# A fused two-layer MoE and gated-recurrence kernel: a residual update split over two engines, and four places in the orders of three engines

## The chip, the cores and the metric

The kernel runs on one core of a Trainium2 chip. The metric is the device time of one launch in microseconds, the median of the runs shown. The core has a matrix engine (PE), a vector engine (DVE), a scalar engine (ACT), GpSimd (POOL) and SyncE (SP), which issues most DMAs. Each engine works through its own list of instructions in order, and the engines wait for each other on semaphores.

## The reference

x has 4 sequences of 512 tokens of 128 values (2048 tokens). Three layers follow each other: half a mixture-of-experts FFN, a gated recurrence, and the FFN again with the same weights.

```python
x = x + 0.5 * ffn(layernorm(x))          # top-1 of 8 experts, 128 -> 512 -> 128
x = x + attn(layernorm(x))
x = x + 0.5 * ffn(layernorm(x))

def attn(u):                             # u is the layer-normed x
    xn = layernorm(u, ln_g, ln_b)
    x_t = xn @ W_up_l.T + b_up_l;  r_t = xn @ W_up_r.T + b_up_r
    x_c = silu(conv4(x_t))
    x_skip, q, k = x_c @ W_skip.T + b_skip, x_c @ W_q.T + b_q, x_c @ W_k.T + b_k
    v, o = x_t @ W_v.T + b_v, sigmoid(x_t @ W_o.T + b_o)
    i, f = soft_cap(x_c @ W_i.T + b_i), soft_cap(x_c @ W_f.T + b_f)
    # scan over tokens, 8 heads of 64: c = fe*c + ie*v k^T; n = fe*n + ie*k; h = c q / max(n.q, 1)
    hn = layernorm per head(o * h)
    return ((hn + x_skip) * silu(r_t)) @ W_down.T + b_down + u
```

The last line matters here: the layer's own input u and the bias b_down are added to its result. So the new x is x + u + b_down + (...) @ W_down.T, where u = (x - mean) * rstd.

## The kernel before

All tokens stay in SBUF in the tile X (128 tokens x 16 tiles x 128). The kernel has three stages. FFN 0 sends the tokens to slots by expert, works through 23 blocks of 128 slots, and gathers the results. Then the recurrence works through the four sequences: a loop (Fori) over sequences 0 to 2, and sequence 3 written out once more, since it prepares FFN 1 in place of a next sequence. FFN 1 is the last stage.

A sequence b is cut into 4 chunks c of 128 tokens. The scan is computed per chunk by matrix products: scores (k q), decays (exponentials of gate sums, from the PSUM bank DM), the state CS carried from chunk to chunk, and the values. Three chains follow each chunk on DVE: centre (H2, which begins the per-head norm), then ACT's squares of H2, DVE's variance, POOL's roots (a power), DVE's norm_products and gate, which writes OUT. PE transposes OUT (transpose_out), ACT copies the transposed tile out of the PSUM bank TR to OUTT (out_t), PE multiplies it by W_down (down_out), and DVE adds it to X (update_x). TR is a single bank and its uses have a fixed order (TR_USES, L336), so each use waits until the one before it has been read: k_tokens (the transposed keys) also goes through it. The two banks PJ alternate in the same manner for all projections (PJ_USES, L327): q3 and k1 share a bank.

While sequence b is computed, the head of sequence b+1 is prepared inside its chunks: norm_moments in chunk 0 (mean, variance, and UB = x - mean), POOL's norms (LA[:, 6] is u's rstd, LA[:, 7] the scale of the second norm), scale_norm in chunk 1 (ZB = UB * LA[:, 7]), head_z, head_x and silu in chunk 2, head_gates in chunk 3, and after chunk 3 the eight projections head_qk (q0 to q3, k0 to k3). open_sequence (L1213) then makes the columns of the gates, the scores and the first decays of the next sequence. The order of each engine's list is written out by hand in its chunk() and sequence(): L747 and L781 for ACT, L1160 and L1222 for PE, L1851 and L1893 for DVE, L534 for POOL.

add_u (L1676) adds u and b_down to X: four scalar_tensor_tensor instructions (X = UB * rstd + X, one per 128 tokens) and one tensor_tensor for b_down. It stands at the end of DVE's sequence, after gate(b, 3) and ahead of weigh(b + 1, 0, 0), and once ahead of the loop. In DVE's list a do() waits for the end of its own instruction before the next one starts, a did() does not; PER (L1926) is the number of such instructions in a pass.

Of the kernel before, what the change touches and what calls it, by code (L numbers as in the profile page):

```python
# [20 lines left out]
ALU = mybir.AluOpType  # L21
# [3 lines left out]
P = 128  # L25
# [73 lines left out]
def macaron(nc, x, consts, colpack, rowpack, w_router, w1, w2, b2, wul, wult, wurt, wqt, wkt, wskt, wvt, wot,  # L99
# [10 lines left out]
    with ExitStack() as ctx:  # L110
# [3 lines left out]
        def sem(name):  # L114
            return ctx.enter_context(nc.semaphore(name))
# [190 lines left out]

        w2_loaded, w_high, w_low = sem("w2_loaded"), sem("w_high"), sem("w_low")
        xt_high, xc_high, xc_low = sem("xt_high"), sem("xc_high"), sem("xc_low")
        a_var, a_rstd, z_ready = sem("a_var"), sem("a_rstd"), sem("z_ready")
        pj_full, pj_free = sem("pj_full"), [sem(f"pj_free_{i}") for i in range(2)]  # L310
        tr_full, tr_free = sem("tr_full"), sem("tr_free")
        tanh_ready, xc_ready, rows_ready = sem("tanh_ready"), sem("xc_ready"), sem("rows_ready")
# [148 lines left out]
        def _(pool):  # L461
# [60 lines left out]
            def norms(b):  # L522

                pool.wait_ge(a_var, b + 1)
                g.tensor_tensor(LA[:, 6:8, :], LA[:, 4:6, :], MHALF[:, 0:8].rearrange("p (i j) -> p i j", i=2),  # L525
                                ALU.pow).then_inc(a_rstd, 1)

            def roots(b, c):


                pool.wait_ge(hvar_ready, b * NC + c + 1)
                g.tensor_tensor(HS[:, 3, :], HS[:, 2, :], MHALF[:, 0:H], ALU.pow).then_inc(roots_ready, 1)  # L532

            def sequence(b, last):  # L534
                if not last:
                    norms(b + 1)
                else:
                    rstd(1, 0)
                roots(b, 0)
                roots(b, 1)  # L540
                if not last:
                    roots(b, 2)
                    roots(b, 3)
                    return

                pool.wait_ge(*pj_full_at(b, "s3"))
                token_numbers(1)
                roots(b, 2)
                roots(b, 3)
                pool.wait_ge(slots_filled[1], 16 * NFILL)  # L550
                pool.wait_ge(pos_ready[1], 1)
                pool.wait_ge(xn_ready[1], EARLY)
                scatter(1, 0, AMID, scattered_early)
                rstd(1, 1)
                scatter(1, AMID, EARLY, scattered_early)

            ffn(0)
            pool.wait_ge(cols_loaded, 48)
            norms(0)
            with pool.Fori(0, NB - 1) as b:  # L560
                sequence(b, False)
            sequence(NB - 1, True)
# [4 lines left out]
        def _(act):  # L567
# [179 lines left out]
            def chunk(b, c, last):  # L747
                nxt = (b, c + 1) if c < NC - 1 else None if last else (b + 1, 0)
                if c:
                    decays(b, c, 0)  # L750
                if c == 3:
                    out_t(b, 1)
                if last and c == 3:
                    xn_channels(1, 2)
                if nxt:
                    take(*nxt, "v")
                if c == 2:
                    out_t(b, 0)
                decays(b, c, 1)
                if c:  # L760
                    squares(b, c - 1)
# [19 lines left out]
            def sequence(b, last):  # L781
                for c in range(NC):
                    chunk(b, c, last)
                if not last:
                    for m in range(3):
                        head_qk(b + 1, m)
                if not last:
                    head_qk(b + 1, 3)
                out_t(b, 2)
                squares(b, 3)  # L790
                if not last:
                    for m in range(4, 8):
                        head_qk(b + 1, m)
                    take(b + 1, 0, "s")
                    head_columns(b + 1)
                out_t(b, 3)
                if not last:
                    decays(b + 1, 0, 0)
# [30 lines left out]
        def _(pe):  # L829
# [330 lines left out]
            def chunk(b, c, last):  # L1160
# [3 lines left out]
                if c:  # L1164
                    decays(b, c, 0)
                    scores(b, c)
                if c == 3:
                    transpose_out(b, 1)
                if last and c == 3:
                    xn_channels(1, 2)  # L1170
                if nxt:
                    project(*nxt, "v")
                if c == 0:
                    k_tokens(b, 0)
                if c == 2:
                    transpose_out(b, 0)
                decays(b, c, 1)
                if last and c == 3:
                    early_logits(0)
# [33 lines left out]
            def open_sequence(b, between=None):  # L1213

                head_columns(b)
                if between:
                    between()
                scores(b, 0)
                pe.wait_ge(m3_ready, b + 1)
                decays(b, 0, 0)  # L1220

            def sequence(b, last):  # L1222
                for c in range(NC):
# [32 lines left out]
        def _(dve):  # L1256
# [414 lines left out]
            def scale_norm(b):  # L1671

                dve.wait_ge(a_rstd, b + 1)
                v.tensor_tensor(ZB[:, :, 1:], UB[:, :, 1:], bc(LA[:, 7, :], [P, 4, D - 1]), ALU.mult).then_inc(z_ready, 1)

            def add_u(b):  # L1676


                for j in range(4):
                    t = X[:, bass.ds(b * 4 + j, 1), :].rearrange("p a d -> p (a d)")  # L1680
                    did(v.scalar_tensor_tensor(out=t, in0=UB[:, j, :], scalar=LA[:, 6, j:j + 1], in1=t,
                                               op0=ALU.mult, op1=ALU.add))
                step.settle()
                xs = X[:, bass.ds(b * 4, 4), :]
                do(v.tensor_tensor(xs, xs, row("bdown", D).unsqueeze(1).to_broadcast([P, 4, D]), ALU.add))

            def low_weights():

# [234 lines left out]
            gate_rows(0)  # L1923
            gate_copies(0)
            weigh(0, 0, 0)
            PER = 74  # L1926
            with dve.Fori(0, NB - 1) as b:
                step.loop(b, PER)
                sequence(b, False)
# [78 lines left out]
```

## Time and profile before

| | |
|---|---|
| time, median of 3 runs | 467.92 us (467.27 to 468.0) |
| time of the profiled execution | 467.92 us, its span 466.1 us |
| PE matmul busy, share of the span | 384.5 us (83%), 3002 instructions |
| DVE busy | 346.9 us (74%), 1060 instructions |
| ACT busy | 216.7 us (46%), 557 instructions |
| POOL busy | 122.8 us (26%), 121 instructions |

```profile
## 2 busy tenths in 40 slices
PE   5538899925899999999999999999999865299970
PEld 5412799923777777877778777788778864199970
DVE  2683577767529998869989689989699786577763
ACT  2541344433565555545584555565555821244430
POOL 5276144521002101111110011111031117634450
PEclk9999799975999999999999999999999955599996
```

Each digit is the busy share of a slice of 11.65 us in tenths. The recurrence fills slices 10 to 32 (about 105 to 385 us): PE is at 9 almost throughout, its granted clock (PEclk) at the full 2.4 GHz inside the loop, and DVE between 6 and 9. POOL has almost nothing to do there. At either end stand the two FFN stages.

### The profile page before, as it was taken

What the parts mean: (1) busy time and instruction counts of PE and PEld (TensorE: products, weight loads), DVE (VectorE), ACT (ScalarE), POOL (GpSimd) and SP (SyncE); (2) the same over time, 40 slices, a digit from 0 to 9 for tenths busy, and PEclk for the clock granted to TensorE, in tenths of its full rate; (3) what the DMA queues carried; (4) which work ended last, traced back from release to release, by engine and by line L of the source; (5) the groups of instructions that cost most, each with busy time, mean ns of one, the idle gap of its engine ahead of it and who ended that gap; (6) DMA issues with size and microseconds to landing.
All of it is one profiled execution on the core that took longest, in us unless ns stands there. A gap on an engine that the chain in (4) does not pass through costs nothing.

```text
span 466.1 us, 10059 instructions
## 1 busy us (share of the span) xinstructions
PE 384.5 (83%) x3002; PEld 323.5 (69%) x3003; DVE 346.9 (74%) x1060; ACT 216.7 (46%) x557; POOL 122.8 (26%) x121
## 2 busy tenths in 40 slices
PE   5538899925899999999999999999999865299970
PEld 5412799923777777877778777788778864199970
DVE  2683577767529998869989689989699786577763
ACT  2541344433565555545584555565555821244430
POOL 5276144521002101111110011111031117634450
PEclk9999799975999999999999999999999955599996
DMA  9991122139940000000000000000001301212216
GB/s 284 363 403 56 46 71 68 56 101 368 344 142 1 1 1 1 2 0 0 0 0 0 0 0 0 0 0 0 0 1 29 155 0 40 74 52 69 68 46 186
DMA packets 25660, 35.32 MB, mean 76 GB/s; under 512 B 3521, under 2 KB 17729, under 8 KB 25121
## 3 DMA queue, kind: packets, MB, share of 16 engines
q1 hardware_dynamic: 21554, 26.24, 17.6%
q0 software_dynamic: 2496, 5.13, 3.3%
q10 hardware_dynamic: 1584, 3.63, 2.3%
q8 instruction: 13, 0.21, 0.2%
q14 instruction: 13, 0.11, 0.1%
HBM read 17.52 MB, written 17.47 MB: 75 GB/s over the span
## 4 chain that ended last, share of the span: by engine, by line
issue 45%; PE 31%; DVE 11%; POOL 5%; DMA 4%; ACT 2%; SPq 1%; DVEq 0%; POOLq 0%; ACTq 0%
PE bank L833 28%; POOL HS L532 4%; DMA QKT<-by_token 2%; POOL LA L525 1%; PE bank L950 1%; PE bank L854 1%; DMA by_token<-YB,IDX 1%; DMA WR<-w_router 1%; DVE X L1280 1%; ACT WVT L725 1%; SPq L417 1%; DVE ST L1290 1%; DMA XB<-slots 0%; DVE HS L1823 0%; POOL by_token L518 0%
## 5 line engine op out<-in xcount | busy, mean ns | idle before, releaser
L532 POOL TENSOR_TENSOR HS<-HS,MHALF 128x8 f32<-128x8 f32 x16 | 26.3, 1644 | 159.6 <-DVE HS L1824 159.6
L518 POOL DMA_INDIRECT by_token<-YB,IDX x46 | 44.2, 960 | 57.1 <-DVE YB L1521 56.5
L725 ACT ACTIVATE WVT<-bank,AC 128x128 f32<-128x128 f32 x128 | 36.6, 376 | 37.5 <-PE bank L833 37.5
L833 PE MATMUL bank<-XBT,W1R 128*128 128x128 f32 x368 | 52.3, 288 | 1.1 <-DVE W1R L1509 1.0
L833 PEld LDWEIGHTS bank<-XBT,W1R 128*128 128x128 f32 x368 | 47.6, 202 | 2.2 <-ACT XBT L631 1.4
L833 PE MATMUL bank<-W,HT 128*128 x368 | 49.1, 277 | 0.0
L833 PEld LDWEIGHTS bank<-W,HT 128*128 128x128 f32 x368 | 45.2, 194 | 0.3
L689 ACT ACTIVATE QKT<-bank,COLS 128x512 f32<-128x512 f32 x32 | 22.0, 687 | 32.0 <-PE bank L833 32.0
L494 POOL DMA_INDIRECT slots<-XN,POS x32 | 31.5, 985 | 16.7 <-issue 16.7
L637 ACT ACTIVATE HT<-bank,W1R 128x128 f32<-128x128 f32 x92 | 28.8, 364 | 14.2 <-PE bank L833 11.0
L1515 DVE TENSOR_SCALAR HT<-bank,W1R 128x128 f32<-128x128 f32 x92 | 28.0, 346 | 9.6 <-PE bank L833 8.0
L833 PE MATMUL bank<-VX,WOT 128*128 128x65 f32 x256 | 33.7, 287 | 0.0
L1778 DVE TENSOR_TENSOR WOT<-bank,WVT 128x512 f32<-128x512 f32 x32 | 21.9, 685 | 14.9 <-ACT WVT L725 14.8
L631 ACT ACTIVATE XBT<-bank 128x128 f32<-128x128 f32 x46 | 12.6, 278 | 42.7 <-PE bank L950 27.4
L833 PEld LDWEIGHTS bank<-VX,WOT 128*128 128x128 f32 x256 | 31.4, 200 | 1.1
L525 POOL TENSOR_TENSOR LA<-LA,MHALF 128x8 f32<-128x8 f32 x4 | 8.0, 2000 | 72.5 <-DVE LA L1667 72.5
L1508 DVE COPY OUT<-B 128x128 f32 x46 | 11.0, 238 | 18.1 <-issue 13.5
L833 PEld LDWEIGHTS bank<-CS,QS 64*128 64x128 f32 x256 | 16.4, 196 | 8.5 <-DVE QS L1785 5.6
L833 PE MATMUL bank<-WDT,OUTT 128*128 128x128 f32 x128 | 19.9, 303 | 2.6 <-ACT OUTT L744 1.9
L950 PE MATMUL bank<-K,XB 128*128 128x128 f32 x46 | 13.2, 295 | 10.4 <-DMA XB<-slots 7.5
L833 PE MATMUL bank<-CS,QS 64*128 64x65 f32 x256 | 18.6, 287 | 3.2 <-DVE QS L1785 3.2
L833 PEld LDWEIGHTS bank<-WDT,OUTT 128*128 128x128 f32 x128 | 17.4, 208 | 4.5 <-ACT OUTT L744 3.0
(337 smaller groups left out, 967.3 us busy)
## 6 DMA issues: line engine op xcount, KB each, us to landing
slots<-FILL SPq DMA_DIRECT2D x37, 258.0 KB, 6.7
W<-w SPq DMA_DIRECT2D x2, 2048.0 KB, 8.0
XB<-slots SPq DMA_DIRECT2D x46, 64.5 KB
W<-w SPq DMA_DIRECT2D x1, 2064.0 KB
QKT<-by_token SPq DMA_DIRECT2D x8, 256.0 KB, 4.0
slots<-QKT SPq DMA_DIRECT2D x1, 1483.5 KB, 11.5
X<-x SPq DMA_DIRECT2D x4, 256.0 KB, 5.8
out<-X SPq DMA_DIRECT2D x4, 256.0 KB, 2.4
```

The lines of the kernel that those rows point to most:

```text
L494: g.indirect_dma_start(out=slots[f], out_offset=bass.IndirectOffsetOnAxis(ap=POS[:, t:t + 1], axis=0), in_=XN[f][:, t, :], in_offset=None) ...
L518: g.indirect_dma_start(out=by_token[f], out_offset=bass.IndirectOffsetOnAxis(ap=IDX[:, j:j + 1], axis=0), in_=YB[:, j, :], in_offset=None) ...
L525: g.tensor_tensor(LA[:, 6:8, :], LA[:, 4:6, :], MHALF[:, 0:8].rearrange("p (i j) -> p i j", i=2), ALU.pow).then_inc(a_rstd, 1)
L532: g.tensor_tensor(HS[:, 3, :], HS[:, 2, :], MHALF[:, 0:H], ALU.pow).then_inc(roots_ready, 1)
L631: a.activation(XBT[:, j % 2, :], bank[j % 2][:, 0:P], ACT.Copy).then_inc(xbt_copied[f], 1)
L637: ins = a.activation(HT[:, j % 2, c, :], bank[2 + j % 2][:, c * P:(c + 1) * P], ACT.Relu, bias=W1R[:, j % 2, F + c:F + c + 1])
L689: a.activation(QKT[:, m, :], PJ[i][:, :], ACT.Identity, bias=col("bq", m)).then_inc(pj_free[i], 1)
L725: ins = a.activation(DT[:, hf, m, :], DM[:, m * P:(m + 1) * P], ACT.Exp, bias=AC[:, c, h:h + 1])
L833: return t_.matmul(o, l, r, start=start, stop=stop, skip_group_check=True)
L950: t_.transpose(bank[j % 2][:, 0:P], XB[:, j, 0:D], ident).then_inc(xbt_full[f], 1)
L1515: ins = v.tensor_scalar(HT[:, j % 2, 2 + c, :], bank[4 + j % 2][:, c * P:(c + 1) * P], W1R[:, j % 2, F + 2 + c:F + 3 + c], 0.0, ALU.add, A ...
L1778: v.tensor_tensor(PT[:, hf, :, :].rearrange("p m t -> p (m t)"), SB[hf][:, :], DT[:, hf, :, :].rearrange("p m t -> p (m t)"), ALU.mult).th ...
```

## The change

On DVE, scale_norm gets one more instruction, UB = UB * LA[:, 6], and signals u_ready. On POOL, a new add_bdown adds b_down to UB and signals ubd_ready; it stands between the first two roots of a sequence and once ahead of the loop. add_u is left with one instruction, X = X + UB. On ACT and PE, four pieces change their places: the transposition and copy of chunk 0's output go ahead of the v projection in chunk 2; k_tokens(b, 0) goes ahead of v in chunk 0; in open_sequence the decays go ahead of the scores; and inside the loop ACT's squares(b, 3) goes ahead of head_qk 3 and out_t(b, 2), with out_t(b, 2) behind head_qk 3 as before.

```diff
--- before.py
+++ after.py
@@ -306,7 +306,8 @@
 
         w2_loaded, w_high, w_low = sem("w2_loaded"), sem("w_high"), sem("w_low")
         xt_high, xc_high, xc_low = sem("xt_high"), sem("xc_high"), sem("xc_low")
-        a_var, a_rstd, z_ready = sem("a_var"), sem("a_rstd"), sem("z_ready")
+        a_var, a_rstd, z_ready, u_ready = sem("a_var"), sem("a_rstd"), sem("z_ready"), sem("u_ready")
+        ubd_ready = sem("ubd_ready")
         pj_full, pj_free = sem("pj_full"), [sem(f"pj_free_{i}") for i in range(2)]
         tr_full, tr_free = sem("tr_full"), sem("tr_free")
         tanh_ready, xc_ready, rows_ready = sem("tanh_ready"), sem("xc_ready"), sem("rows_ready")
@@ -525,6 +526,12 @@
                 g.tensor_tensor(LA[:, 6:8, :], LA[:, 4:6, :], MHALF[:, 0:8].rearrange("p (i j) -> p i j", i=2),
                                 ALU.pow).then_inc(a_rstd, 1)
 
+            def add_bdown(b):
+
+                pool.wait_ge(u_ready, b + 1)
+                g.tensor_tensor(UB[:, :, :], UB[:, :, :],
+                                row("bdown", D).unsqueeze(1).to_broadcast([P, 4, D]), ALU.add).then_inc(ubd_ready, 1)
+
             def roots(b, c):
 
 
@@ -537,6 +544,8 @@
                 else:
                     rstd(1, 0)
                 roots(b, 0)
+                if not last:
+                    add_bdown(b + 1)
                 roots(b, 1)
                 if not last:
                     roots(b, 2)
@@ -557,6 +566,7 @@
             ffn(0)
             pool.wait_ge(cols_loaded, 48)
             norms(0)
+            add_bdown(0)
             with pool.Fori(0, NB - 1) as b:
                 sequence(b, False)
             sequence(NB - 1, True)
@@ -748,14 +758,12 @@
                 nxt = (b, c + 1) if c < NC - 1 else None if last else (b + 1, 0)
                 if c:
                     decays(b, c, 0)
-                if c == 3:
-                    out_t(b, 1)
+                if c >= 2:
+                    out_t(b, c - 2)
                 if last and c == 3:
                     xn_channels(1, 2)
                 if nxt:
                     take(*nxt, "v")
-                if c == 2:
-                    out_t(b, 0)
                 decays(b, c, 1)
                 if c:
                     squares(b, c - 1)
@@ -784,11 +792,12 @@
                 if not last:
                     for m in range(3):
                         head_qk(b + 1, m)
+                if last:
+                    out_t(b, 2)
+                squares(b, 3)
                 if not last:
                     head_qk(b + 1, 3)
-                out_t(b, 2)
-                squares(b, 3)
-                if not last:
+                    out_t(b, 2)
                     for m in range(4, 8):
                         head_qk(b + 1, m)
                     take(b + 1, 0, "s")
@@ -1164,16 +1173,14 @@
                 if c:
                     decays(b, c, 0)
                     scores(b, c)
-                if c == 3:
-                    transpose_out(b, 1)
+                else:
+                    k_tokens(b, 0)
+                if c >= 2:
+                    transpose_out(b, c - 2)
                 if last and c == 3:
                     xn_channels(1, 2)
                 if nxt:
                     project(*nxt, "v")
-                if c == 0:
-                    k_tokens(b, 0)
-                if c == 2:
-                    transpose_out(b, 0)
                 decays(b, c, 1)
                 if last and c == 3:
                     early_logits(0)
@@ -1215,9 +1222,9 @@
                 head_columns(b)
                 if between:
                     between()
-                scores(b, 0)
                 pe.wait_ge(m3_ready, b + 1)
                 decays(b, 0, 0)
+                scores(b, 0)
 
             def sequence(b, last):
                 for c in range(NC):
@@ -1672,17 +1679,14 @@
 
                 dve.wait_ge(a_rstd, b + 1)
                 v.tensor_tensor(ZB[:, :, 1:], UB[:, :, 1:], bc(LA[:, 7, :], [P, 4, D - 1]), ALU.mult).then_inc(z_ready, 1)
+                dve.wait_ge(z_ready, b + 1)
+                v.tensor_tensor(UB[:, :, :], UB[:, :, :], bc(LA[:, 6, :], [P, 4, D]), ALU.mult).then_inc(u_ready, 1)
 
             def add_u(b):
 
-
-                for j in range(4):
-                    t = X[:, bass.ds(b * 4 + j, 1), :].rearrange("p a d -> p (a d)")
-                    did(v.scalar_tensor_tensor(out=t, in0=UB[:, j, :], scalar=LA[:, 6, j:j + 1], in1=t,
-                                               op0=ALU.mult, op1=ALU.add))
-                step.settle()
                 xs = X[:, bass.ds(b * 4, 4), :]
-                do(v.tensor_tensor(xs, xs, row("bdown", D).unsqueeze(1).to_broadcast([P, 4, D]), ALU.add))
+                dve.wait_ge(ubd_ready, b + 1)
+                do(v.tensor_tensor(xs, xs, UB[:, :, :], ALU.add))
 
             def low_weights():
 
@@ -1923,7 +1927,7 @@
             gate_rows(0)
             gate_copies(0)
             weigh(0, 0, 0)
-            PER = 74
+            PER = 70
             with dve.Fori(0, NB - 1) as b:
                 step.loop(b, PER)
                 sequence(b, False)
```

## Rows read from the trace of the kernel before

**Rows 1.** Waits view, matrix engine, second pass of the loop (196 to 261 us); columns: total us, times, longest

```profile
PE bank L1061 <- DVE X L1849: 0.9, 2, 0.6
PE bank L833 <- DVE QS L1785: 0.6, 2, 0.3
PE bank L1151 <- DVE OUT L1842: 0.5, 2, 0.3
PE bank L833 <- ACT OUTT L744: 0.3, 1, 0.3
```

**Rows 2.** Timeline, vector engine, second chunk of that pass; columns: start us, duration us, instruction, [idle before]

```profile
215.85 0.68 DVE L1785 TENSOR_TENSOR QS<-QKT,E 128x512 f32<-128x512 f32 x1
...
217.04 0.68 DVE L1674 TENSOR_TENSOR ZB<-UB,LA 128x508 f32<-128x508 f32 x1
217.64 0.68 DVE L1830 TENSOR_TENSOR W1R<-W1R,HS 128x512 f32<-128x512 f32 x1
218.36 0.69 DVE L1831 TENSOR_TENSOR W1R<-W1R,ROWS 128x512 f32<-128x512 f32 x1
...
225.59 0.28 DVE L1849 TENSOR_TENSOR X<-X,bank 128x128 f32 x1
```

**Rows 3.** Timeline, matrix engine, third chunk of that pass

```profile
223.84 1.16 PE L833 MATMUL bank<-WDT,OUTT 128*128 128x128 f32 x8 [0.30 <-ACT OUTT L744]
...
225.92 0.66 PE L1061 MATMUL bank<-K,QKT 128*128 128x128 f32 x4 [0.22 <-DVE X L1849]
```

**Rows 4.** Timeline, scalar engine, end of that pass

```profile
251.56 0.69 ACT L689 ACTIVATE QKT<-bank,COLS 128x512 f32<-128x512 f32 x1 [0.92 <-PE bank L833]
252.15 0.59 ACT L744 ACTIVATE OUTT<-bank 128x512 f32<-128x512 f32 x1
252.91 0.63 ACT L739 ACTIVATE W1R<-W1R 128x512 f32<-128x512 f32 x1 [0.17 <-DVE W1R L1818]
253.45 0.67 ACT L689 ACTIVATE QKT<-bank,COLS 128x512 f32<-128x512 f32 x1
```

**Rows 5.** Timeline, matrix engine, end of that pass and start of the next

```profile
253.19 1.05 PE L833 MATMUL bank<-WDT,OUTT 128*128 128x128 f32 x8
...
260.58 0.65 PE L1151 MATMUL bank<-K,OUT 128*128 128x128 f32 x4 [0.27 <-DVE OUT L1842]
261.17 1.16 PE L833 MATMUL bank<-QKT 64*128 64x128 f32 x16
262.26 0.39 PE L833 MATMUL bank<-MASKB,IDB 128*128 128x512 bf16 x1
...
262.71 1.11 PE L833 MATMUL bank<-WDT,OUTT 128*128 128x128 f32 x8
263.57 0.47 PE L833 MATMUL bank<-WVH,XTH 128*128 128x512 f32 x1
...
265.16 0.66 PE L1061 MATMUL bank<-K,QKT 128*128 128x128 f32 x4 [0.65 <-DVE X L1849]
265.65 0.38 PE L833 MATMUL bank<-MASKB,IDB 128*128 128x512 bf16 x1
```

**Rows 6.** Timeline, vector engine, the same turn of the loop

```profile
260.37 1.13 DVE L1681 SCALAR_TENSOR_TENSOR X<-UB,LA,X 128x128 f32 x4
...
264.22 0.69 DVE L1778 TENSOR_TENSOR WOT<-bank,WVT 128x512 f32<-128x512 f32 x1 [1.99 <-ACT WVT L725]
```

**Rows 7.** Timeline, GpSimd, start of the kernel and second pass

```profile
15.31 0.53 POOL L503 MEMSET ZB<- 128x512 f32 x1
...
214.82 1.64 POOL L532 TENSOR_TENSOR HS<-HS,MHALF 128x8 f32<-128x8 f32 x1 [5.24 <-DVE HS L1824]
226.75 1.64 POOL L532 TENSOR_TENSOR HS<-HS,MHALF 128x8 f32<-128x8 f32 x1 [10.29 <-DVE HS L1824]
```

**Rows 8.** Timeline, ahead of the loop: scalar, matrix and vector engine

```profile
133.51 0.22 ACT L699 ACTIVATE DEC<-bank 128x16 f32<-128x16 f32 x1
...
133.05 1.16 PE L833 MATMUL bank<-QKT 64*128 64x128 f32 x16
...
110.32 0.69 DVE L1701 TENSOR_TENSOR XTL<-bank,XTH 128x512 fp32r<-128x512 f32 x1 [0.85 <-ACT XTH L657]
```

## The prediction, made before the changed kernel was run

> **What bounds the kernel now.** I read the busy slices first, then PE's waits in one pass of the loop, then the timelines of PE, DVE and ACT around each place that the change touches. In the slices PE is at nine tenths through the whole recurrence, so it looks as if PE alone set the pace. The waits say more: in one pass of about 65 us PE stands still 2.3 us in the four longest groups, 2.0 of it for DVE (X, QS, OUT) and 0.3 for ACT's OUTT [rows 1]. So two engines hand the limit to each other. From QS in chunk 1 to update_x in chunk 2 (215.85 to 225.88) no instruction of DVE has an idle time ahead of it, and at its end PE waits for it [rows 2, 3]. At the turn of the loop it is the other way: DVE sits idle 1.99 us ahead of weigh while ACT waits for PE's decays [rows 6]. An instruction taken from DVE at the turn is therefore worth nothing, and one added in chunk 1 costs its full length. That is what this change does.
>
> **scale_norm's new instruction (chunk 1).** ZB to the next instruction takes 0.60 us where nothing is waited for (217.04 to 217.64), and 0.72 us where DVE waits for its own result (217.64 to 218.36) [rows 2]. Now ZB is followed by such a wait (0.72) and UB's product by none (0.60), in place of one step of 0.60: +0.72 us. Everything behind it moves: norm_products(0), new_state(1), gate(0), centre(1), weigh(2), and update_x(0), which ended at 225.88 and which k_tokens(3) on PE started 0.04 behind, after waiting 0.22 [rows 2, 3]. PE has no slack there, so PE is late by the same 0.72 and so is the rest of the pass. The bounds are 0.60 (if the wait were free) and 0.76, and no gain is possible, since nothing is taken away in chunks 0 to 2.
>
> **Chunk 0's output moved ahead of v in chunk 2.** It removes ACT's lateness with OUTT, 0.30 us [rows 3]. But PE then waits for update_x at k_tokens(3), which DVE sets: the 0.30 is only waited at another place, so 0 in the loop (at best -0.30 per pass). In the last sequence no norm work lies on DVE in chunk 1 and I take some -0.25 once, from the same wait.
>
> **squares(b, 3) ahead of head_qk 3.** This is the term that decides. squares needs H2, which DVE's centre(3) ends at 252.88; ACT started it at 252.91 after a wait for DVE, even though it came behind q3 (251.56) and out_t(2) (252.15) [rows 4]. ACT's list is in order: now q3 waits behind squares. squares at 252.91, q3 at 253.45 (+0.54), out_t(2) at 254.04 (q3 to out_t took 0.59), its end at 254.63, and PE's down_out(2) at 254.68, against 253.19 before [rows 4, 5]: +1.49 us on PE. Queued behind that wait on PE are k1 to k3, s0, the columns and transpose_out(3), and behind q3 on ACT the four copies of k. Nothing is gained for it: variance(3), the only reader of the squares, comes behind DVE's gate_rows and found them ready long before. Could DVE have ended centre(3) earlier? It and PE's q products both follow from QS(3), so they move together.
>
> How much is passed on: at transpose_out(3) PE waited 0.27 for OUT, so 1.49 - 0.27 = 1.22 of it is left at 260.58, now 261.80 [rows 5]. PE goes from being early by 0.27 or so to being late, and DVE's gap ahead of weigh does not save it.
>
> **Decays ahead of scores, k_tokens ahead of v (the turn).** Steps on PE from rows 5: transpose_out 0.59 (260.58 to 261.17), scores 1.09, decays 0.45, down_out 0.86 to the next start and 1.11 to its last result, k_tokens 0.49, v 0.80 (263.57 to 265.16 less the wait of 0.65 is 0.94, of which some 0.15 overlap what follows where nothing waits). From 261.80: decays at 262.48 (0.09 later than the transposition allows, for the DM bank: ACT's last column copy ends 0.68 us behind PE's columns, 133.05 to 133.73 [rows 8]), scores 262.93, down_out 264.02, its result 265.13. update_x(3) takes 0.28 and about 0.05 on each side, so k_tokens starts at 265.50, v at 265.99, and the odd decays at 266.79. Before they started at 265.65 [rows 5]: +1.14, that is 1.22 carried and 0.08 gained by the order. ACT's exponentials start 1.09 us earlier relative to PE and weigh with them, but k_tokens waits for update_x(3), which waits for down_out(3), behind the scores as before. That is why the earlier decays bring so little. Bounds of this edit alone: -1.09 (if weigh were the limit) and 0.
>
> **add_u.** The four instructions from 260.37 and their waits, 1.17 us, go [rows 6]. They lie in front of the idle 1.99 us, so 0 (worth 1.17 a pass if that cover were gone). The wait for ubd_ready is over long before.
>
> **add_bdown on POOL.** No row shows such an add. A 128x512 memset, one stream, took 0.53 us; two reads and one write at that rate are at most 1.58 (an estimate from it) [rows 7]. POOL idled 10.29 us ahead of the second root, between 216.46 and 226.75, and the add becomes ready at about 218.4: hidden on POOL. The open question is whether DVE, whose next instructions read two SBUF tiles each, is held up by it. The nearest row says no: QS read two SBUF tiles from 215.85 in the middle of POOL's 1.64 us root (214.82 to 216.46) and took 0.68 as always [rows 2, 7]. I take 0 and keep 1.58 a pass as the other end; below zero nothing is possible.
>
> The Trainium skill speaks against this place (SBUF — State Buffer, "Who interferes with whom"): a DVE instruction with two SBUF inputs and a GpSimd instruction that reads SBUF exclude each other, the second blocked until the first ends. QS under the root contradicts this for 8 elements a partition; no row has 512. With its 2.6 cycles an element at 1.2 GHz (GPSIMD Engine Reference, "Elementwise — side-by-side cycle accounting") the add would last 1.1 us, an estimate, and a fully blocked DVE would make the change some 4 us dearer in sum.
>
> **Ahead of the loop.** UB's product falls into the idle 0.85 us ahead of low_xt(0) [rows 8]: 0. The shorter add_u(0) is followed by a wait for ACT: 0. In open_sequence(0) no transposition lies between the columns and the decays: the scores started at 133.05, and the decays now have to wait for ACT's last column copy, 133.51 + 0.22 = 133.73 [rows 8]. So PE starts 0.7 us late, of which the reordering of k_tokens gives back 0.1 to 0.2: +0.5.
>
> **Sum.** 3 passes x (0.72 + 1.14) = 5.6, + 0.5 ahead of the loop, - 0.25 in the last sequence: +5.8 us. The profiled execution took 467.92 us (span 466.1 and 1.8 around it), the same as the median: 473.7 us. Its own range, from the bounds of the terms, is 472.3 to 475.
>
> **Rivals.**
> POOL's add holds DVE up (chance 0.33). For: DVE's instructions right behind UB's product (norm_products, new_state, gate) all read two SBUF tiles, and 512 elements are 64 times what the root reads. Against: the QS row. Price: the middle of 0.53 and 1.58, 1.05 a pass on a stretch where DVE has no gap, and ahead of the loop some 0.9 (the combine ahead of low_xt(0) has 0.13 us left of its 0.85): 3.2 + 0.9 = 4.1, so 477.8 us.
>
> The stall behind squares is absorbed (0.10). If PE found other slack between 254 and 266, or ACT had room, only the DVE instruction is left: 3 x (0.72 - 0.15) + 0.5 - 0.25 = +2.0, 469.9 us. For it: PE waits once more at k_tokens, 0.65 us [rows 5]. Against: that wait hangs on down_out(3), which is on PE itself and moves with it.
>
> Faster (0.04): the turn is really limited by weigh, because everything of DVE's next sequence lies behind its idle 1.99 us, and exponentials 1.09 us earlier pull the next sequence forward by as much. Price: 3 x (0.72 - 1.09 - 0.30) + 0.25 = -1.8, 466.1 us. It decides only if centre(3) ended before q3, 1.4 us earlier than rows 4 have it, so that squares held nobody, and if k_tokens did not wait for update_x(3).
>
> The rest: no difference (0.03), and dearer still (both of the first two and another late bank, within the 0.50 and 0.33 that I give them; beyond 480 us hardly anything). The likeliest case, +5.8, has 0.50.
>
> About 0.2% (0.9 us) is what a measurement of this kernel can tell from no change. Slower by more than that: 0.50 + 0.33 + 0.10 = 0.93; within it 0.03; faster 0.04. The range that should hold 8 times in 10 takes in the first two cases and part of the third: 471.5 to 479.5 us.
>
> **What would show it.** In the changed trace down_out(2) should wait about 1.4 us for OUTT (L744), three times, and ACT's squares should be followed directly by q3. k_tokens(3) should wait for update_x by 0.9 to 1.2 us in chunk 2 in place of 0.22. PE's wait for OUT at transpose_out(3) should be gone. DVE's idle time ahead of weigh should have grown, since add_u is shorter. POOL's add should last 0.5 to 1.6 us, and the instruction of DVE next to it should start 0.60 or 0.72 us behind its predecessor; if one starts a microsecond late, the first rival holds. A down_out(2) that waits for nothing would make my main term wrong.

## The result: slower by 11 to 16 us

The changed kernel took 483.64 us (median of 4 runs, 481.04 to 485.56), the kernel before 467.6 us beside it: a ratio of 1.034, with a 95% interval of 1.029 to 1.0391. In a second comparison with more runs it was 480.14 us against 469.1, a ratio of 1.0232 (1.0186 to 1.0279). I had forecast 473.7 us and a range of 471.5 to 479.5: the sign was right, the size was not. The trace accounts for 10.75 us, nearly twice my 5.8. The second comparison fits that; the first holds 5 us more that lie outside the recurrence (after_again, below). The step of the prediction that failed is POOL's add beside DVE, which it put at nothing: DVE's instruction beside the add took 0.95 us longer in each pass, and the combine ahead of the loop 1.01. The turn of the loop was mis-sized besides.

The profile of the changed kernel, its slices first (span 479.4 us, 12.0 us a slice):

```profile
span 479.4 us, 10033 instructions
...
PE 384.8 (80%) x2986; PEld 323.3 (67%) x3003; DVE 349.3 (73%) x1048; ACT 215.8 (45%) x557; POOL 129.0 (27%) x125
...
PE   5437999905999799899898998898999875299980
...
PEclk9999799966999999999999999999999955589995
```

PE was busy for 384.8 us, before 384.5: no work was added to it, it stands still more. (It shows 16 instructions fewer, 2986 for 3002, because this trace lacks the records of the first matrix product in 16 of the 32 decays; the second profile of the same kernel has all 3002, with 385.8 us.) In the slices of the recurrence eights and sevens now lie among the nines. The granted clock stands at 9 tenths or more there, the level of 2.4 GHz, as before.

The places of the change show in PE's waits of the second pass (timeline of the matrix engine; columns as in rows 3):

```profile
228.49 0.65 PE L1160 MATMUL bank<-K,OUT 128*128 128x128 f32 x4 [1.34 <-DVE OUT L1846]
...
232.98 0.66 PE L1070 MATMUL bank<-K,QKT 128*128 128x128 f32 x4 [1.03 <-DVE X L1853]
...
261.73 1.16 PE L842 MATMUL bank<-WDT,OUTT 128*128 128x128 f32 x8 [1.29 <-ACT OUTT L754]
...
268.45 0.38 PE L1062 MATMUL bank<-K,AG 128*128 128x128 f32 x2
...
269.94 0.38 PE L842 MATMUL bank<-M,SELQ 128*128 128x128 bf16 x4 [0.49 <-ACT DEC L709]
270.25 1.16 PE L842 MATMUL bank<-QKT 64*128 64x128 f32 x16
271.34 1.16 PE L842 MATMUL bank<-WDT,OUTT 128*128 128x128 f32 x8
273.00 0.66 PE L1070 MATMUL bank<-K,QKT 128*128 128x128 f32 x4 [0.50 <-DVE X L1853]
273.41 0.48 PE L842 MATMUL bank<-WVH,XTH 128*128 128x512 f32 x1
```

The first two answer to rows 3: the 0.30 us for OUTT is gone, but PE waits 1.34 for OUT itself and 1.03 for update_x where it waited 0.22. The third line, at 261.73, is the stall behind squares. The decays' wait for ACT's column copies, at 269.94, is new. It is not 0.49 us: the line is the second product of the decays, and the record of the first (MASKB, 0.2 us earlier) is one of the missing ones. The second profile of the same kernel has it, and the wait is 0.28 us:

```profile
269.97 0.38 PE L842 MATMUL bank<-MASKB,IDB 128*128 128x512 bf16 x1 [0.28 <-ACT DEC L709]
```

The 0.50 of k_tokens at 273.00 answers to the 0.65 in rows 5.

DVE in chunk 1 of the same pass (timeline; rows 2 are its lines of before):

```profile
221.23 0.68 DVE L1789 TENSOR_TENSOR QS<-QKT,E 128x512 f32<-128x512 f32 x1
...
222.43 0.68 DVE L1681 TENSOR_TENSOR ZB<-UB,LA 128x508 f32<-128x508 f32 x1
223.15 0.69 DVE L1683 TENSOR_TENSOR UB<-UB,LA 128x512 f32<-128x512 f32 x1
223.75 0.68 DVE L1834 TENSOR_TENSOR W1R<-W1R,HS 128x512 f32<-128x512 f32 x1
224.47 1.64 DVE L1835 TENSOR_TENSOR W1R<-W1R,ROWS 128x512 f32<-128x512 f32 x1
226.15 0.69 DVE L1837 TENSOR_TENSOR W1R<-W1R,HT 128x512 f32<-128x512 f32 x1
```

and POOL beside it:

```profile
220.21 1.64 POOL L539 TENSOR_TENSOR HS<-HS,MHALF 128x8 f32<-128x8 f32 x1 [5.24 <-DVE HS L1828]
223.92 1.65 POOL L532 TENSOR_TENSOR UB<-UB,ROWS 128x512 f32<-128x512 f32 x1 [2.07 <-DVE UB L1683]
```

L1835 is the product with the row mh_g. It lasted 0.69 us before (L1831, rows 2) and lasts 1.64 now, and POOL's new add lies over it. Both its inputs are in SBUF. At 221.23 QS (two SBUF tiles as well) ran its normal 0.68 us under POOL's root.

Ahead of the loop POOL's add meets DVE's combine, four instructions that also read two SBUF tiles. They took 1.13 us before and take 2.14 now, and low_xt(0), which follows, comes 0.92 later counted from the first norms on POOL (before above):

```profile
108.34 1.13 DVE L1280 SCALAR_TENSOR_TENSOR X<-QKT,RT,X 128x128 f32<-128x128 f32 x4
...
109.72 2.14 DVE L1287 SCALAR_TENSOR_TENSOR X<-QKT,RT,X 128x128 f32<-128x128 f32 x4
```

ACT at the end of the pass (rows 4 before):

```profile
259.98 0.63 ACT L749 ACTIVATE W1R<-W1R 128x512 f32<-128x512 f32 x1 [2.26 <-DVE W1R L1822]
260.52 0.67 ACT L699 ACTIVATE QKT<-bank,COLS 128x512 f32<-128x512 f32 x1
261.09 0.59 ACT L754 ACTIVATE OUTT<-bank 128x512 f32<-128x512 f32 x1
```

ACT stands 2.26 us in front of squares, and for the last 1.4 of them q3 is ready (PE's last product for it ends at 258.60); then it does q3 and out_t(2); PE starts down_out(2) 0.05 us behind it, at 261.73.

**How the time is divided.** The scan writes QS 16 times, and the distance of two QS on DVE does not depend on the FFN stages. It repeats to 0.05 us over passes and runs, but for the third turn, which leads into sequence 3 and is 0.1 us longer in nearly every run, and for the first pass of moments_early_out0 (below). So I use it as the scale for all runs. "Turn" is from QS(3) to the next sequence's QS(0); "ahead" is from the first norms on POOL to the first QS; "last" is from QS(1) to QS(2) in sequence 3.

| us | ahead | QS0-1 | QS1-2 | QS2-3 | turn | last |
|---|---|---|---|---|---|---|
| before | 33.91 | 11.51 | 12.16 | 13.96 | 27.14 | 11.87 |
| changed | 35.44 | 11.51 | 13.84 | 13.96 | 28.65 | 11.53 |
| squares_back | 35.45 | 11.52 | 13.82 | 13.97 | 27.07 | 11.54 |
| split_only | 34.83 | 11.51 | 13.85 | 13.96 | 27.14 | 11.87 |
| orders_only | 34.54 | 11.52 | 12.16 | 13.95 | 28.65 | 11.54 |
| squares_only | 33.91 | 11.51 | 12.15 | 13.98 | 28.24 | 11.86 |
| turn_only | 34.52 | 11.50 | 12.16 | 13.96 | 27.07 | 11.87 |
| squares_decays | 34.50 | 11.51 | 12.17 | 13.95 | 27.89 | 11.87 |
| squares_ktok | 33.92 | 11.51 | 12.17 | 13.96 | 29.05 | 11.88 |
| decays_loop | 33.89 | 11.52 | 12.17 | 13.94 | 26.33 | 11.88 |
| pool_behind_gate | 35.43 | 11.50 | 12.89 | 13.96 | 28.64 | 11.54 |
| pool_half | 34.90 | 11.51 | 13.29 | 13.97 | 28.66 | 11.54 |
| moments_early_out0 | 36.32 | 11.41 | 12.16 | 13.96 | 27.81 | 11.54 |
| stats_early_out0 | 33.90 | 11.36 | 12.16 | 13.97 | 27.12 | 11.53 |
| best | 33.88 | 11.42 | 12.16 | 13.96 | 26.33 | 11.54 |

(second pass of each; the profiled execution). Changed against before: 1.53 ahead of the loop, 1.68 in chunk 1 and 1.51 to 1.52 at the turn in each of three passes, -0.34 in the last sequence: 1.53 + 3 x 3.20 - 0.34 = 10.8 us.

### The profile page after: what moved, and what is told of

It is laid out like the page before. It is cut to its first block, busy times and chain, and to the rows that moved or that the text cites. A ratio compares the mean times of both kernels' runs of the same rounds, so it can differ in the third digit from the quotient of the medians.

```text
span 479.4 us, 10033 instructions
## 1 busy us (share of the span) xinstructions
PE 384.8 (80%) x2986; PEld 323.3 (67%) x3003; DVE 349.3 (73%) x1048; ACT 215.8 (45%) x557; POOL 129.0 (27%) x125
## 4 chain that ended last, share of the span: by engine, by line
PE 46%; DVE 27%; issue 10%; ACT 10%; DMA 4%; POOL 1%; DVEq 1%; SPq 1%; ACTq 0%; POOLq 0%
PE bank L842 42%; ACT WVT L735 3%; ACT E L744 2%; DVE W1R L1835 2%; DVE X L1287 2%; DMA QKT<-by_token 1%; PE bank L959 1%; DVE W1R L1818 1%; DVE W1R L1822 1%; DVE HS L1820 1%; PE bank L1070 1%; DVE W1R L1834 1%; PE bank L863 1%; DMA by_token<-YB,IDX 1%; DVE XCL L1710 1%
## 5 line engine op out<-in xcount | busy, mean ns | idle before, releaser
L842 PEld LDWEIGHTS bank<-W,HT 128*128 128x128 f32 x368 | 46.2, 197 | 0.3
L842 PE MATMUL bank<-M,SELQ 128*128 128x128 bf16 x192 | 18.7, 220 | 4.3 <-ACT DEC L709 2.4
```

The source lines that it names most:

```text
L842: return t_.matmul(o, l, r, start=start, stop=stop, skip_group_check=True)
```

## Experiments: one part at a time

**squares_back.** The changed kernel with ACT's old order:

```diff
-                if last:
-                    out_t(b, 2)
-                squares(b, 3)
                 if not last:
                     head_qk(b + 1, 3)
-                    out_t(b, 2)
+                out_t(b, 2)
+                squares(b, 3)
```

> The changed kernel with ACT's squares(b, 3) put back behind out_t(b, 2). My theory of three prices per pass (0.73 us for the extra DVE product, 0.95 us for a DVE instruction held up by POOL's add, 1.48 us for squares ahead of q3) expects 3 x 1.5 = 4.5 us less than the changed kernel, a pass of 66.5 us in place of 67.97, and no wait at down_out(2). The rival, that the lateness would arise at the turn anyway from the new order of decays and k_tokens, expects less than 1.5 us.

475.19 us against 469.7 (ratio 1.0127, 1.0063 to 1.0191). The turn is 27.07 us, 1.58 less than with the change, chunk 1 is unchanged at 13.82, and down_out(2) waits for nothing. Without this one move the other new orders cost nothing at the turn.

**split_only, orders_only, squares_only.** The kernel before with the division of add_u alone (and its two additions on POOL); with the four places alone; with squares alone (the reverse of the diff above). The core of the first:

```diff
+                dve.wait_ge(z_ready, b + 1)
+                v.tensor_tensor(UB[:, :, :], UB[:, :, :], bc(LA[:, 6, :], [P, 4, D]), ALU.mult).then_inc(u_ready, 1)
...
-                do(v.tensor_tensor(xs, xs, row("bdown", D).unsqueeze(1).to_broadcast([P, 4, D]), ALU.add))
+                dve.wait_ge(ubd_ready, b + 1)
+                do(v.tensor_tensor(xs, xs, UB[:, :, :], ALU.add))
```

> The kernel before with only add_u divided over DVE and POOL, and the four orders of before. Three prices: a pass of 64.76 + 0.73 + 0.95 = 66.4 us, and 0.9 us ahead of the loop, so 467.6 + 5.0 + 0.9 = 473.5 us. Rival: the turn's shorter add_u gives something back, then under 472 us. If the FFN stages have a lateness of their own that comes with the division, more than 475 us.

> The kernel before with only the four new places (chunk 0's output, k_tokens, decays, squares) and add_u as it was. Three prices: a pass of 64.76 + 1.48 = 66.2 us, + 0.6 ahead of the loop, - 0.25 in the last sequence: 467.6 + 4.8 = 472.4 us. Rival: the places were found for the shorter add_u, and with the long one the turn costs another microsecond per pass: 475 us or more.

> The kernel before with one thing changed: squares(b, 3) ahead of head_qk 3. Three prices: PE waits 1.2 to 1.3 us at down_out(2), of which 0.27 is found again at transpose_out(3): + 1.2 us per pass, 471.2 us. Rival: PE's wait is absorbed at the turn by the idle 1.99 us ahead of weigh: 467.6 to 468.5 us.

475.01 us (1.0131, 1.0067 to 1.0195), 476.14 (1.0125, 1.009 to 1.016) and 474.39 (1.0105, 1.0073 to 1.0137), all against 469.7. Against the 469.7 us beside them that is 5.3, 6.4 and 4.7 us more, where 5.9, 4.8 and 3.6 were expected. The times scatter too much to check the expectations to a microsecond; the intervals of QS do. The time of orders_only reaches the 475 us of its rival, but its turn is 28.65 us as in the changed kernel, not a microsecond longer, so the rival does not hold. The division costs 1.69 in chunk 1 and 0.92 ahead of the loop and leaves the turn at 27.14: add_u's shortening by four instructions is worth nothing, the cover holds. The four places cost 1.51 at the turn and 0.63 ahead of the loop (there the decays alone: 34.50 us in squares_decays, 33.92 in squares_ktok, both below). The two halves share no interval, apart from the start, and add up to the whole: 1.69 + 1.51 = 3.20. squares alone is 1.10, as its theory said (1.2).

## Experiments: what POOL's add does to DVE

**pool_behind_gate.** The same add, a few microseconds later, beside DVE instructions that read PSUM:

```diff
                 roots(b, 0)
                 if not last:
+                    pool.wait_ge(outg_ready, b * NC + 2)
                     add_bdown(b + 1)
```

> The changed kernel, with POOL's add waiting also for gate(b, 0), so that it runs beside DVE's centre, whose next 1.3 us read PSUM and at most one SBUF tile. If POOL's add holds up only DVE instructions with two SBUF inputs, no DVE instruction gets longer by more than 0.4 us and the pass shrinks from 67.97 to 67.0 to 67.4 us. If any POOL instruction of this size slows DVE, one of centre's instructions is 0.9 us longer and the pass stays at 67.97.

479.6 us against 469.1 (1.019, 1.0126 to 1.0255). Timeline of that kernel, DVE and POOL:

```profile
227.69 0.69 DVE L1836 TENSOR_TENSOR W1R<-W1R,ROWS 128x512 f32<-128x512 f32 x1
...
230.71 1.28 POOL L532 TENSOR_TENSOR UB<-UB,ROWS 128x512 f32<-128x512 f32 x1 [5.65 <-DVE OUT L1847]
...
230.81 0.20 DVE L1811 RECIPROCAL DN<-DN 128x8 f32<-128x8 f32 x1
231.04 0.42 DVE L1812 TENSOR_TENSOR W1R<-bank,DN 128x256 f32<-128x256 f32 x1
231.50 0.42 DVE L1814 TENSOR_TENSOR W1R<-bank,DN 128x256 f32<-128x256 f32 x1
232.05 0.69 DVE L1819 SCALAR_TENSOR_TENSOR W1R<-XN,W1R 128x512 f32<-128x512 f32 x1
```

L1836 is back at 0.69 us, no DVE instruction of this chunk is longer than before, and POOL's add itself is 1.28 us in place of 1.65. The interval QS1-2 fell from 13.84 to 12.89: 0.95 for the conflict, and the remaining 0.73 is DVE's extra product. The first reading holds. Ahead of the loop the add stands where it stood, and the 35.43 us are unchanged.

**pool_half.** The changed kernel with the add over 256 in place of 512 elements a partition; it leaves out b_down for half of the tokens.

```diff
-                g.tensor_tensor(UB[:, :, :], UB[:, :, :],
+                g.tensor_tensor(UB[:, 0:2, :], UB[:, 0:2, :],
```

> The changed kernel with POOL's add over 2 of the 4 token groups only (256 elements a partition; b_down is left out for the other two). If DVE's second instruction behind UB's product is held until POOL's reads end, it lasts about 0.69 + half of the 0.95 = 1.15 us, and the pass is 67.5 us. If a conflict costs a fixed time, it lasts 1.64 as before. If the size of POOL's instruction must pass a threshold, it is back at 0.69.

476.89 us in one run; the pass is 67.4 us.

```profile
222.36 0.69 DVE L1834 TENSOR_TENSOR W1R<-W1R,HS 128x512 f32<-128x512 f32 x1
223.08 1.10 DVE L1835 TENSOR_TENSOR W1R<-W1R,ROWS 128x512 f32<-128x512 f32 x1
...
222.52 1.10 POOL L532 TENSOR_TENSOR UB<-UB,ROWS 128x256 f32<-128x256 f32 x1 [2.07 <-DVE UB L1683]
```

DVE's instruction lasts 1.10 us: held for 0.41 where 512 elements held it for 0.95. The price goes with POOL's length. Ahead of the loop it does too: the combine takes 1.60 us there, where it took 2.14 and 1.13. The records fit this order, though they do not show it directly: POOL's add starts at 222.52 under L1834 and is itself held back until that ends at 223.05; then it runs to 223.62, and L1835 needs its own 0.5 to 0.6 us from there.

The Trainium skill (SBUF — State Buffer, "Who interferes with whom") says that a DVE instruction with two SBUF inputs and a GpSimd instruction that reads SBUF exclude each other. The runs agree: 1.64 us beside the 512-element add, 0.69 away from it, and no effect on L1812 and L1814, which read one SBUF tile. The same page of the Trainium skill ("Summary: rules for kernel authors") adds that the second one to issue fully blocks until the first finishes. POOL's root does not fit that: QS ran in 0.68 us from 221.23, inside the root's 220.21 to 221.85. Whether the root had done its reading by then, no run shows.

## Experiments: the turn of the loop

**turn_only.** The kernel before with decays ahead of scores and k_tokens ahead of v, on PE alone.

```diff
+                else:
+                    k_tokens(b, 0)
...
-                if c == 0:
-                    k_tokens(b, 0)
...
-                scores(b, 0)
...
+                scores(b, 0)
```

> The kernel before with only decays ahead of scores and k_tokens ahead of v. My prediction had it gain 0.08 us per pass. The runs so far (66.28 with all four places, 65.90 with squares alone) say that it costs up to 0.4: a pass of 64.9 to 65.2 us in place of 64.77, and 0.6 us ahead of the loop. Rival: a pass of 64.7.

469.65 us in one run. The turn takes 27.07 us: -0.07, the 0.08 of my prediction, and the rival is right. So the two moves are harmless as a pair, but all four places cost 28.65 where squares alone costs 28.24. Which of the two is it?

**squares_decays, squares_ktok.** squares with one of the two moves each (the two halves of the diff above).

> The kernel before with squares ahead of q3 and decays ahead of scores, k_tokens and chunk 0's output where they were. If the 0.39 us that the four places cost beyond squares alone come from the decays' wait for ACT's column copies (0.49 us at DM), the turn from QS(3) to QS(0) takes 28.6 to 28.7 us. If they come from k_tokens, it takes 28.2.

> The kernel before with squares ahead of q3 and k_tokens ahead of v, decays behind scores as before. By the reading of the wait at DM, the turn takes 28.2 to 28.3 us, as with squares alone; if v's later start (ACT's copy of v falls between the odd decays) is what costs, 28.6.

474.07 and 474.77 us in one run each. Both expectations missed, and in opposite directions. With decays first the turn is 27.89, 0.35 below squares alone; with k_tokens first it is 29.05, 0.81 above. PE at the turn in these two kernels, decays first above:

```profile
258.50 1.16 PE L834 MATMUL bank<-WDT,OUTT 128*128 128x128 f32 x8 [1.30 <-ACT OUTT L744]
...
266.69 0.38 PE L834 MATMUL bank<-M,SELQ 128*128 128x128 bf16 x4 [0.49 <-ACT DEC L699]
```

```profile
257.73 1.16 PE L834 MATMUL bank<-WDT,OUTT 128*128 128x128 f32 x8 [1.32 <-ACT OUTT L744]
...
266.71 0.39 PE L834 MATMUL bank<-M,SELQ 128*128 128x128 bf16 x4 [0.16 <-issue]
...
269.38 0.66 PE L1062 MATMUL bank<-K,QKT 128*128 128x128 f32 x4 [1.34 <-DVE X L1850]
```

The wait for ACT's column copies is there in the upper one (0.49 us, of which some 0.2 are again the missing record of the first product), and the turn is still shorter: I had read a visible wait as a cost. In the lower one k_tokens waits 1.34 us for update_x with nothing beside it. In the kernel before, v's 0.8 us filled that time and 0.65 were left [rows 5].

**decays_loop.** Only the decays ahead of the scores, and only inside the loop:

```diff
-                scores(b, 0)
+                if not between:
+                    scores(b, 0)
                 pe.wait_ge(m3_ready, b + 1)
                 decays(b, 0, 0)
+                if between:
+                    scores(b, 0)
```

> The kernel before with only the decays ahead of the scores, and only inside the loop (ahead of the loop as before). The runs with squares say: decays alone -0.37 us at the turn, k_tokens alone +0.76; without squares the two together gave -0.07. If the two edits simply add up there too, with k_tokens again at +0.8, this one gives -0.8 and the turn takes 26.3 us in place of 27.14. Rival: it is worth at most what it gave with squares, 26.7 to 26.8; third: PE's wait for OUT is what decides and it gives nothing, 27.1.

The turn takes 26.33 us: -0.81, and the first reading holds. Timeline of PE there:

```profile
262.63 0.65 PE L1151 MATMUL bank<-K,OUT 128*128 128x128 f32 x4 [0.25 <-DVE OUT L1845]
...
264.75 1.16 PE L833 MATMUL bank<-WDT,OUTT 128*128 128x128 f32 x8
265.67 0.48 PE L833 MATMUL bank<-WVH,XTH 128*128 128x512 f32 x1
...
266.45 0.61 PE L1061 MATMUL bank<-K,QKT 128*128 128x128 f32 x4
```

k_tokens waits for nothing. In rows 5 it waited 0.65 for update_x(3), which stood on DVE behind weigh, which waited for ACT's exponentials (rows 6: 1.99 idle). Decays first bring the exponentials forward, so weigh and update_x come sooner. Moving k_tokens ahead of v gives that away: 27.07 - 26.33 = 0.74 us, about v's length. The two edits are two prices, -0.81 and +0.74, and not the small one that I had made of them.

With squares late the second stays at 0.81 and 0.76 (28.65 - 27.89), and the first shrinks to -0.35. The reason shows when one counts from the gate's columns on PE (K,AG) to QS(0). With the decays first this takes 8.48 us, on time (decays_loop) and late (squares_decays). With the scores first it takes 9.31 us on time and only 8.84 in squares_only: there OUT is ready when the late PE comes to transpose it, so the scores start 0.92 us behind the columns in place of 1.38. The decays cannot use that, for they also need ACT's column copies: they start 1.27 us behind the columns in turn_only and in the second profile of the changed kernel alike. So it is the old order that gets 0.47 us back from the lateness, and the new one nothing.

The time itself, 469.93 us in one run, tells nothing of this: in its trace the recurrence is 2.5 us shorter, and the stages ahead of it and behind it are 4.5 us longer (after_again, below).

## Experiments: versions meant to beat both

**moments_early_out0** moved norm_moments (1.9 us of DVE without UB's subtraction) ahead of the first key copy in chunk 0, and took over the early output of chunk 0.

```diff
+                    if not last:
+                        norm_moments(b + 1)
...
-                    norm_moments(b + 1)
+                    subtract_mean(b + 1)
```

> A version of the kernel before that should beat it: the moments of the next sequence (1.9 us of DVE) move from DVE's gapless stretch in chunk 0 into its idle time at the start of the chunk, and chunk 0's output goes ahead of v. If DVE is what PE waits for in chunks 1 and 2, the waits for QS, OUTT, X and GR go (0.34 + 0.30 + 0.22 + 0.17): a pass of 63.7 us and 3 to 3.5 us less in all, 464 us where before has 467.6. Rival: the early moments delay the key copies and scores product of chunk 0, and the pass stays at 64.8 or grows.

475.82 us against 469.1 (1.0138, 1.0085 to 1.0191), slower, where 3 to 3.5 us less were expected. PE now waits for the key copy, which frees TR (waits of the second pass):

```profile
PE bank L1059 <- DVE X L1849: 1.4, 2, 0.8
PE bank L1059 <- DVE KW L1762: 0.7, 1, 0.7
```

The 0.7 us for KW was not there before, and it is the turn's 27.81; the third turn, into sequence 3, where nothing is moved, is back at 27.24 (before 27.25). Most of the loss lies at the start of the loop, though: there PE waits 1.95 us for the key copy, 2.4 us are lost ahead of the first QS (36.32 against 33.91) and 1.0 in the first QS0-1 (12.50), 3.4 of the 4.2 us by which the recurrence is longer. The rival holds.

**stats_early_out0** moves only the bn_stats to that place, as a function norm_stats of their own.

> A second try at beating the kernel before: only the four bn_stats of the next sequence (0.87 us of DVE) move between the first two key copies, where DVE idles 0.93 us, and chunk 0's output goes ahead of v. The first try failed because the first key copy came late and held TR. Here the key copies should not be late by more than 0.1 us: QS(0) to QS(1) 10.7 us in place of 11.51, a pass 0.8 to 0.9 us shorter, 2.5 to 3 us less in all. Rival: PE is then the limit at QS(1) and only the 0.34 us of its wait are gained.

467.98 us against 469.13 (0.998, 0.9947 to 1.0012): no difference that can be told. QS0-1 fell by 0.15, not by 0.8. DVE then waits for PE's values in centre(0):

```profile
208.80 0.16 DVE L1804 TENSOR_SCALAR DN<-bank 128x4 f32<-128x4 f32 x1 [0.55 <-PE bank L831]
```

So the stretch of DVE that I had called gapless had another limit 0.15 us behind it: a stretch without idle time does not say that shortening it helps.

**best**: decays_loop, chunk 0's output ahead of v, and the bn_stats of the run above.

> A version of the kernel before made of what the runs found useful: decays ahead of scores inside the loop only, chunk 0's output ahead of v, the bn_stats between the key copies. Added up from single runs: 3 x (0.13 + 0.37 to 0.87) + 0.33 = 1.8 to 3.3 us less in the recurrence, 0.4 to 0.7% of the time, which 5 rounds may or may not tell from the scatter of the FFN stages; the trace's turn (26.3 to 26.8 us) and chunk 0 (11.38) tell it in any case.

467.66 us against 470.11, a ratio of 0.995 (0.9919 to 0.9981). The recurrence is 3 x (0.81 + 0.09) + 0.33 + 0.03 = 3.1 us shorter in the trace, and the time 2.5 us. It beats the kernel before by half a percent, and so the changed one, which did not run beside it.

**after_again.** The changed kernel itself, for the 5 us of the first comparison that no interval of QS explains.

> The changed kernel itself, beside the others and in more rounds. The passes and the two ends of the recurrence account for 3 x 3.20 + 1.53 - 0.38 = 10.8 us of the 16.0 us measured. If the other 5 us belong to the kernel, it comes out 16 us above the kernel before again, and its FFN stages are longer in the trace. If they are scatter of the FFN stages, it comes out nearer to 11 us above.

480.14 us (478.62 to 482.86) against 469.1: 11.0 us. The trace has the same passes. What differs from run to run lies on either side of the recurrence. Ahead of it the first norms on POOL start at 105.65 us in the kernel before, at 106.31 and 106.62 in the two profiles of the changed one, at 108.52 in decays_loop and at 110.51 in pool_behind_gate, though the edits of these kernels touch nothing in the FFN stages. In the last, DVE waits 12.0 us in front of the copies of the bias fold, in the kernel before 7.9, where the view names PE's products (waits of the first 62 us, before above):

```profile
DVE BIF L1641 <- PE bank L833: 7.9, 1, 7.9
```

```profile
DVE BIF L1649 <- remote: 12.0, 1, 12.0
```

Behind the last QS there are 95.3 us in the kernel before, 97.2 and 95.7 in the two profiles of the changed one, 96.9 in decays_loop. So in the first comparison the profiled execution, 13.3 us above the kernel before, has 10.75 in the recurrence, 0.7 ahead of it and 1.9 behind it. The other executions of that comparison have no trace. That such scatter made their 5 us was therefore not shown; that they belong to the change is unlikely after the second comparison.

## The prediction, step by step

**DVE's extra product**, +0.72 predicted: 0.73 (pool_behind_gate against before, 12.89 - 12.16). Right, and it is passed on in full.

**Chunk 0's output ahead of v**, 0 in the loop and -0.25 in the last sequence: 0 and -0.33. Right.

**squares ahead of q3**, +1.49 at down_out(2), of which 1.22 remains: the distance from QS(3) to down_out(2) grew from 11.22 to 12.70, +1.48, and squares alone costs 1.10 at the turn. Right in kind and near in size.

**Ahead of the loop**, +0.5: 0.63 for the orders; 0.92 more came from the add. It is the combine, longer by 1.01, less the 0.1 that was left in front of low_xt(0): my first rival's 0.9.

**POOL's add beside DVE**, 0 predicted, 0.95 a pass measured and 0.92 ahead of the loop, together 3.8 of the 5 us that I was short. This is the step that failed. I had the right mechanism as a rival, with a price of 1.05 and a chance of 0.33, and took 0 as the value since the nearest row showed no conflict. That row was far: a root over 8 elements has little to read in its 1.64 us. What I had in hand against it was the rule of the Trainium skill, and the number of elements, 64 times larger, and I gave the row the greater weight. That the rival's price came so near (1.05 for 0.95) is in part luck, since it was the middle of two bounds. I had also looked for an instruction that starts late, and it is one that lasts longer.

**The turn**, +1.14 predicted with squares, 1.51 measured: mis-sized by 0.37 a pass, 1.1 us in all. I had the two PE moves give 0.08 in every case. That is what they do alone (-0.07), but as a difference of -0.81 and +0.74, and the first depends on how late PE is: with squares in front it is -0.35. My reason for the small gain, that k_tokens waits for down_out(3) as before, was wrong: earlier decays are worth 0.81 by themselves, and it is the place of k_tokens that takes it back.

The 0.37 can be followed on PE, in the lines above and in the second profile, whose record of the decays is whole. From down_out(2) at 261.73 to the gate's columns at 268.45 it took 6.72 us, where I had carried over 6.60 from before (253.19 to 259.79): +0.12. The decays came 1.27 behind the columns (268.70 to 269.97) in place of my 1.20 (262.48 less 259.79 + 1.49): +0.07. The scores followed after 0.53 in place of 0.45, k_tokens 1.66 behind down_out(3) in place of 1.48, and v 0.41 behind them in place of 0.49: +0.08, +0.18, -0.08. That adds up to the 0.37. Seen as a whole it is simpler: from the columns to QS(0) it takes 9.23 us in turn_only and in the changed kernel alike, so the 0.27 that I subtracted because PE no longer waits for OUT are not gained, and the rest is the 0.12.

**add_u's shortening**, 0 predicted: the turn of split_only is 27.14, as before. Right; DVE's idle time ahead of weigh grew from 1.99 to 3.54 us in the changed kernel.

Both together, the add and the turn, explain 4.9 of the 4.95 us between my 5.8 and the trace's 10.75. The range reached to 479.5 and so missed both medians: its upper end was the price of one rival, with no room for it and a turn dearer than my steps, nor for the scatter of the FFN stages.

## What to carry to other kernels

Before an elementwise piece goes to GpSimd, list what the vector engine executes in the microseconds behind its release: if those instructions read two SBUF tiles, the one that meets it gets longer, here by 0.95 us for 512 elements and 0.41 for 256, and by nothing a few instructions later, beside PSUM reads. On an in-order engine an instruction moved forward onto a result that is not there yet holds up everything behind it, so compare its operand's time with the ready time of what it overtakes. Price moves one at a time even where they seem to belong together, since two of opposite sign look harmless as a pair, and a wait that appears in the trace can be part of a gain.

## What the runs showed of the hardware

The conflict seems to go both ways. POOL's add lasts 1.28 us beside DVE's PSUM reads and 1.65 where it starts under a DVE instruction with two SBUF tiles, which fits that it first has to let that one end, and then DVE's next one lasts 1.64 in place of 0.69; for 256 elements it is 1.10 and 1.10. DVE's delay grows by 0.54 us for 256 elements more, 2.1 ns an element, as does POOL's own length (0.76 to 1.30 us ahead of the loop). I had not expected DVE's records to show this as a longer instruction rather than as an idle time: the waits view names nobody for it, and only the mean duration of the line gives it away.
